# A decoder layer on eight cores: stacking the first queries with selecting matmuls, a ring of three banks, whole value units, and five splits of maxima on GpSimd

## The chip, the cores and the metric

The kernel runs on the 8 cores of one Trainium2 chip. Each core computes one batch element and exchanges nothing with the others. The time is device microseconds of the slowest core: 166.14 us is the median of three runs (165.58 to 166.48).

## The reference, cut to what matters

Each core has T = 512 tokens of width D = 256. One decoder layer is computed in float32:

```python
x = layernorm(x + linear_attention(x))        # elu+1 features, 16 heads of 16
q, k, v = x @ Wq.T + bq, ctx @ Wk.T + bk, ctx @ Wv.T + bv      # 16 heads of 16
x = layernorm(x + softmax(q k^T / 4) v @ Wo.T + bo)            # cross attention
x = layernorm(x + moe_ffn(x))                 # 4 experts (LoRA), the 2 best of them
```

The change lies in the cross attention and in the work that leads up to it.

## The kernel before, in words

**Exact scores from bfloat16.** The scores of cross attention are made of bfloat16 products. q and k are each split into three bfloat16 parts (`q_part`, `k_part`), and six products of parts are stacked as 6 x 16 = 96 rows (`ROWS`) of the tiles `QS` and `KS`, one slot per head, so that one matmul over 96 rows gives the float32 score of a head. The parts lie with features and heads mixed over partitions; the stacked tiles need 16 features on 16 neighbouring partitions. This regrouping is done by DMAs on SP's queue: `stack_K` (L343, six of 256 KB) and `stack_Q` (L349, twelve of 128 KB, six for each of two chunks of 128 features). Chunk 0 holds heads 0 to 7.

**Maxima.** For the softmax, the row maxima of the scores are found first. There are 4 groups of 4 heads, with 4 tiles of 128 queries per head: 64 tiles (`max_scores`, L1072, matmul at L1085), each 128 queries x 512 keys in one PSUM bank. VectorE takes the negative maximum of each (`row_max`, L762, L767). The banks are `MX` = (4, 5), taken in turn. The first six tiles (`EARLY`) do not wait for the stacked queries: they multiply float32 `q2` by a copy of k in which all but one head is zero (`kmask`, made on ScalarE at L554 with `headmask` and `headbias`), matmul at L1077.

**Splits and rows.** After each 8 tiles (half a group, k = 0 to 7) the maxima are split into three bfloat16 parts (`split_max`, L770: cast, subtract, cast, subtract, each on 128x8 elements, all on VectorE). TensorE transposes them (`max_rows`, L1088, L1095, eight transposes) into bank `MB` = 7, and ScalarE (VectorE for k = 7) copies them into three more rows of `QS` (`rows_copy`, L567, line L516). These rows are waited for by the scores proper.

**The loop.** 32 pairs p, each two heads of 128 keys x 512 queries (`scores`, L1105, L1112), go into banks 0 to 3; ScalarE takes the exponential (L591); `values` (L1116, L1124) multiplies float32 probabilities by V, four heads in four column groups of the array, into bank `OB` = 6. A unit of values is 4 heads x 128 keys; 16 units. Units 0 to 11 are issued in halves of 256 queries, one half per pair, from p = 6. Between them TensorE issues the maxima of later groups (`MAX_TILES`): 12 tiles ahead of the loop, 3 in each of the first four pairs and then 2. `out_rows`, `att2_columns` and `max_rows` share bank 7 (`take_MB`).

**Orders.** Every engine's order is written out by hand; all waits are on semaphores. TensorE's order: latent and q projections, kv, the linear attention's context (L1014), half of the first cross key projection (L1019, line L976), the attention product (L1025), the other halves between the transposes (L1028 to L1037), the output projection and V (L984), the normed x transposed, the query projection of chunk 0 (L970), tiles of maxima, the loop, the output projection and the feed-forward part. GpSimd's order from the maxima on: the q parts of chunk 1 (L450 to L454), four operations on `loraB` (L461 to L464), six DMAs of it (L466), then five pieces of feed-forward weights, two operations each (L470, L472).

Of the kernel before, what the change touches and what calls it, by code (L numbers as in the profile page):

```python
# [41 lines left out]
MB = 7  # L42

# [4 lines left out]
EARLY = 6  # L48
MAX_LEAD = 12
MAX_STEP = (3, 3, 3, 3) + (2,) * 28  # L50
# [4 lines left out]
for _p in range(NG * GH * 2):  # L55
    _first = MAX_TILES[-1][2] if MAX_TILES else MAX_LEAD
    MAX_TILES.append((_first, _first + (2 if _p < 4 else 1), _first + MAX_STEP[_p]))

VALUES_LAG = 6
OUT_AFTER = (15, 26, 31, None)  # L60
PROBS = 6
# [7 lines left out]
def decoder_layer(nc, d):  # L69
# [28 lines left out]
    with ExitStack() as ctx:  # L98
# [14 lines left out]
        headmask = sb("headmask", [P, HL])  # L113
        headbias = sb("headbias", [P, HL])
# [39 lines left out]
        with ExitStack() as early:  # L154
# [20 lines left out]
            kmask = kexp[:, :, :].rearrange("p j n -> p (j n)").rearrange("p (h t) -> p h t", t=T)  # L175
            kv = sb_early("kv", [P, NT, KV])
            ctxbd = sb_early("ctxbd", [P, C, P + HL])
            zden = sb_early("zden", [P, NT, C, HL])
            kf = sb_early("kf", [P, C, T])
# [47 lines left out]
        QS_in = [sem(f"QS_in{c}") for c in range(C)]  # L227
        w_o2_in = sem("w_o2_in")
# [9 lines left out]
        mask_ready, bias_ready = sem("mask_ready"), sem("bias_ready")  # L238
# [27 lines left out]
        kmask_ready, q2_ready = sem("kmask_ready"), sem("q2_ready")  # L266
        nm_step, nm_split = sem("nm_step"), sem("nm_split")
        rows_done, rows_ready = sem("rows_done"), sem("rows_ready")
# [19 lines left out]

        EARLY_HEADS = -(-EARLY // NT)

        X2T_BANK = (OB, MX[1])

        LAST_BANK = (MB, SC[1] + 1)

# [17 lines left out]
        SETUP_IDENT, SETUP_MASK, SETUP_V, SETUP_K, SETUP_ALL = 4, 7, 8, 9, 14  # L312
# [12 lines left out]
        def _(sp):  # L325
# [17 lines left out]
            def stack_K(part, signal):  # L343
                sp.wait_ge(signal, C)
                for t in range(NTERM):
                    if K_PART[t] == part:
                        sp.dma_start(KS[t * DH:(t + 1) * DH, :, :], k_part[part][:, :, :]).then_inc(KS_in, 16)

            def stack_Q(c, part, signal, count):  # L349
                sp.wait_ge(signal, count)  # L350
                for t in range(NTERM):
                    if Q_PART[t] == part:
                        sp.dma_start(QS[t * DH:(t + 1) * DH, c:H:C, :], q_part[part][:, c, :]).then_inc(QS_in[c], 16)  # L353
# [15 lines left out]
            sp.wait_ge(QS_in[1], 16 * NTERM)  # L369
            sp.wait_ge(mx_free, EARLY)  # L370
# [11 lines left out]
        def _(pool):  # L382
# [7 lines left out]
            for m in (ident, identb):  # L390
# [8 lines left out]
                                         pattern=[[DH, HL], [0, DH]], channel_multiplier=-1))  # L399
            step(nc.gpsimd.memset(V[:, :, :, DH:2 * DH], 1.0))  # L400
# [36 lines left out]
            pool.wait_ge(KS_in, 16 * NTERM)  # L437
# [11 lines left out]
            pool.wait_ge(q2_ready, C)  # L449
# [7 lines left out]

            pool.wait_ge(loraB_in, 16)
# [9 lines left out]
            for i, (raw, high, low, arrived) in enumerate(PIECES[:POOL_PIECES]):  # L468
                pool.wait_ge(arrived, 16)
# [25 lines left out]
        def _(act):  # L495
# [50 lines left out]
            act.wait_ge(aT_done, 1)  # L546
            copy(attT[:, 0, :], ps[:, 6, :]).then_inc(attT_act, 1)
            K_high(1, 5)
            K_mid(0)
            K_mid(1)  # L550

            act.wait_ge(bias_ready, 1)
            for j in range(EARLY_HEADS):
                nc.scalar.activation(kmask[:, j, :], ps[:, 0, :], ACT.Identity, bias=headbias[:, j:j + 1],  # L554
                                     scale=headmask[:, j:j + 1]).then_inc(kmask_ready, 1)
# [4 lines left out]
            def Q_high(c, bank):  # L560
                act.wait_ge(Q_done, c + 1)
                nc.scalar.activation(q2[:, c, :], ps[:, bank, :], ACT.Identity, bias=b_q2[:, c:c + 1])\
                    .then_inc(q2_ready, 1)
                nc.scalar.activation(q_part[0][:, c, :], ps[:, bank, :], ACT.Identity, bias=b_q2[:, c:c + 1])\
                    .then_inc(qhi_ready, 1)

            def rows_copy(k):  # L567
# [3 lines left out]
                     ps[ROWS:MROWS, MB, :].bitcast(BF16).rearrange("p (j t) -> p j t", t=T)).then_inc(rows_ready, 1)  # L571
# [7 lines left out]
            def att2T_copy(c):  # L579
                act.wait_ge(a2T_done, c + 1)  # L580
                copy(att2T[:, c, :], ps[:, MB, :]).then_inc(a2T_ready, 1)

            Q_high(0, 0)
            rows_copy(0)
            for p in range(PAIRS):
# [7 lines left out]
                if p == 1:  # L593
                    Q_high(1, OB)
                for n, k in ROWS_AFTER_TILE.items():
                    if p == pair_of(n):
                        rows_copy(k)
# [49 lines left out]
        def _(dve):  # L647
# [34 lines left out]
            def q_sum(c):  # L682
# [5 lines left out]
            dve.wait_ge(setup_pool, SETUP_IDENT)  # L688
            nc.vector.reduce_sum(headmask[:, :], ident[:, :].rearrange("p (d s) -> p s d", s=HL), AX_X)\
                .then_inc(mask_ready, 1)  # L690
            dve.wait_ge(cols_in, 16)
            dve.wait_ge(mask_ready, 1)
            nc.vector.tensor_scalar(headbias[:, :], headmask[:, :], b_k2[:, 0:1], None, ALU.mult).then_inc(bias_ready, 1)  # L693

# [5 lines left out]


            dve.wait_ge(setup_pool, SETUP_MASK)
# [9 lines left out]
            def K_rest(c, bank):  # L712
                dve.wait_ge(khi_ready, c + 1)
                nc.vector.scalar_tensor_tensor(kf[:, c, :], ps[:, bank, :], b_k2[:, c:c + 1], k_part[0][:, c, :], ALU.add,
                                               ALU.subtract).then_inc(kr_ready, 1)

# [28 lines left out]
            K_rest(0, 0)  # L745
            K_rest(1, 5)
# [630 lines left out]
```

## Time and profile before

| | |
|---|---|
| time, three runs | 165.58, 166.14, 166.48 us |
| profiled execution | core 1, the slowest, first to last instruction 165.2 us; the trace has no other time of it, the median is 0.94 us above this span |
| spans of the eight cores | 160.5 to 165.2 us |
| busy, share of the span | TensorE 87%, VectorE 67%, ScalarE 44%, GpSimd 38% |
| mean granted clock of core 1 | 0.962 |
| costliest groups | L767 row maxima 42.9 us on VectorE; L591 exponentials 32.7 us on ScalarE; L1085 23.6 us, L1124 20.1 us and L1112 19.7 us on TensorE |

The stages of core 1, by start times in its trace: start to 27.6 us the linear attention; to 39 us its projection, layer norm, V and the first query projection; 39 to 57.3 us the maxima ahead of the loop; 57.3 to 118.7 us the loop and its last values; then the output projection, the gates and the feed-forward part to 165.2 us.

A busy matmul is a pipelined one whose end is modelled, so that TensorE's 87% is no statement that it is full; what matters is what ends each wait.

### The profile page before, as it was taken

Reading aid. Unit: us, or ns where it says so; the run is one execution under the profiler, and the core shown is the slowest. Engines: PE = TensorE matmul, PEld = TensorE weight load, DVE = VectorE, ACT = ScalarE, POOL = GpSimd, SP = SyncE. Lnnn points to the kernel's source line nnn. Section 1 sums busy time; section 2 is a strip of 40 time slices with the busy share of each in tenths; the row PEclk is TensorE's granted clock in tenths of the full one; section 3 lists DMA queues with packets and bytes.
Section 4 is the critical chain, followed back from the end, with each engine's and each line's share of the span. In section 5 each row is a group of like instructions: output and inputs, shape, how many; then the busy total and the mean of one; then the engine's idle time right before and its main releaser. Section 6 shows DMA issues by size and latency. Waiting matters only on the chain.

```text
span 165.2 us, 2363 instructions; the slowest of 8 cores (160.5 to 165.2 us)
## 1 busy us (share of the span) xinstructions
PE 143.6 (87%) x869; PEld 74.0 (45%) x869; DVE 110.3 (67%) x253; ACT 72.1 (44%) x100; POOL 62.4 (38%) x73
## 2 busy tenths in 40 slices
PE   6599899999907998997798999999997998999910
PEld 2134566863302433331323333333573995689910
DVE  2064757854826489979788979538457184999891
ACT  3017406533000269774466687976313503655011
POOL 6974300740170007039999300000004600499432
PEclk9999999999995699999779999999999999999997
DMA  5996000899980004979400000000000000000003
GB/s 120 197 309 218 0 0 4 124 121 116 117 95 0 0 0 88 123 138 326 146 18 6 0 0 4 0 0 0 4 2 0 4 0 0 0 0 4 0 0 127
DMA packets 7417, 9.96 MB, mean 60 GB/s; under 512 B 1085, under 2 KB 5181, under 8 KB 7406
## 3 DMA queue, kind: packets, MB, share of 16 engines
q1 hardware_dynamic: 6510, 8.76, 27.7%
q10 hardware_dynamic: 704, 0.86, 2.1%
q0 software_dynamic: 192, 0.20, 0.5%
q8 instruction: 7, 0.11, 0.3%
q14 instruction: 4, 0.03, 0.1%
HBM read 5.94 MB, written 0.52 MB: 39 GB/s over the span
## 4 chain that ended last, share of the span: by engine, by line
PE 63%; DVE 18%; DMA 8%; ACT 3%; SPq 2%; POOL 2%; issue 2%; POOLq 0%; ACTq 0%; DVEq 0%
PE ps L1124 10%; PE ps L1085 8%; PE ps L1112 7%; PE ps L1231 7%; PE ps L1253 6%; DVE nm L767 5%; DMA w_dq<-in_attn_Wdq 4%; DMA QS<-q_part 4%; PE ps L976 3%; PE ps L991 3%; PE ps L970 3%; PE ps L1095 3%; DVE stats L655 3%; SPq L353 2%; PE ps L1149 1%
## 5 line engine op out<-in xcount | busy, mean ns | idle before, releaser
L767 DVE TENSOR_REDUCE nm<-ps 128x1 f32<-128x512 f32 x64 | 42.9, 687 | 13.7 <-PE ps L1085 12.5
L591 ACT ACTIVATE prob<-ps 128x1024 f32<-128x1024 f32 x32 | 32.7, 1024 | 13.3 <-PE ps L1112 12.6
L1085 PE MATMUL ps<-KS,QS 96*128 96x512 bf16 x58 | 23.6, 417 | 6.8 <-DMA QS<-q_part 4.4
L1124 PE MATMUL ps<-prob,V 128*32 128x256 f32 x256 | 20.1, 402 | 0.3 <-DVE O L849 0.3
L1112 PE MATMUL ps<-QS,KS 99*128 99x512 bf16 x64 | 19.7, 389 | 0.0
L411 POOL TENSOR_TENSOR rstd<-vareps,half 128x2 f32<-128x2 f32 x6 | 4.5, 751 | 39.6 <-DVE vareps L661 39.6
L1085 PEld LDWEIGHTS ps<-KS,QS 96*128 96x128 bf16 x58 | 5.7, 100 | 24.8 <-DVE nm L767 14.7
L487 POOL TENSOR_TENSOR hid_part<-prob,hid_part 128x512 fp32r<-128x512 f32 x7 | 11.9, 1736 | 11.5 <-ACT hid_part L516 11.5
L516 ACT ACTIVATE QS<-ps 3x1024 bf16<-3x1024 bf16 x7 | 7.1, 1017 | 20.2 <-PE ps L1095 20.2
L991 PE MATMUL ps<-warm 128*128 128x512 bf16 x41 | 13.7, 460 | 1.3 <-DVE warm L648 1.3
L1253 PE MATMUL ps<-w_out_part,hid_part 128*128 128x256 f32 x96 | 12.5, 289 | 0.0
L1231 PE MATMUL ps<-x2T_part,w_i_part 128*128 128x256 f32 (+1 forms) x72 | 12.5, 327 | 0.0
L1253 PEld LDWEIGHTS ps<-w_out_part,hid_part 128*128 128x128 f32 x96 | 12.0, 189 | 0.3
L1124 PEld LDWEIGHTS ps<-prob,V 128*32 128x32 f32 x256 | 5.6, 109 | 12.3 <-issue 8.1
L1231 PEld LDWEIGHTS ps<-x2T_part,w_i_part 128*128 128x128 f32 x72 | 10.2, 190 | 1.2 <-issue 0.2
L944 DVE TENSOR_TENSOR prob<-prob,O 128x512 f32<-128x512 f32 x8 | 7.8, 974 | 0.3
L1112 PEld LDWEIGHTS ps<-QS,KS 99*128 99x128 bf16 x64 | 5.5, 99 | 5.0 <-issue 1.9
L512 ACT ACTIVATE x<-x,shift,rstd 128x256 f32<-128x256 f32 x4 | 2.4, 600 | 12.0 <-POOL shift L415 12.0
L991 PEld LDWEIGHTS ps<-warm 128*128 128x128 bf16 x41 | 4.4, 112 | 6.8 <-issue 3.5
L401 POOL MEMSET KS<- 3x8192 bf16 x1 | 6.9, 6919 | 0.1
L693 DVE TENSOR_SCALAR headbias<-headmask,cols 128x8 f32<-128x8 f32 x1 | 2.5, 2485 | 6.2 <-DMA cols<-in_cols 6.2
L1095 PE MATMUL ps<-identb,nm_part 128*3 128x128 bf16 x64 | 5.3, 230 | 1.5 <-DVE nm_part L789 1.3
(181 smaller groups left out, 227.3 us busy)
## 6 DMA issues: line engine op xcount, KB each, us to landing
KS<-k_part SPq DMA_DIRECT2D x6, 256.0 KB, 8.3
QS<-q_part SPq DMA_DIRECT2D x12, 128.0 KB, 5.4
w_i<-in_ffn_WiT SPq DMA_DIRECT2D x1, 1024.0 KB, 5.9
w_out<-in_ffn_WoT SPq DMA_DIRECT2D x1, 1024.0 KB, 8.9
xT<-in_xT SPq DMA_DIRECT2D x2, 256.0 KB, 5.3
ctxT<-in_ctxT ACTq DMA_DIRECT2D x1, 512.0 KB, 11.6
x<-in_x SPq DMA_DIRECT2D x1, 512.0 KB, 11.1
out<-x SPq DMA_DIRECT2D x2, 256.0 KB, 2.1
```

Of the source, the lines that this page charges most:

```text
L487: nc.gpsimd.tensor_tensor(hid_part[1][:, f % HID, :], hid[:, f, :], hid_part[0][:, f % HID, :].bitcast(F32), ALU.subtract).then_inc(hid_lo, 1)
L516: return nc.scalar.activation(dst, src, ACT.Copy)
L591: nc.scalar.activation(prob[:, u % PROBS, 2 * i:2 * i + 2, :], ps[:, SC[p % 2]:SC[p % 2] + 2, :], ACT.Exp, scale=SCALE).then_inc(exp_done, 1)
L767: nc.vector.reduce_max(nm[:, g % 2, t, j:j + 1], ps[:, MX[n % 2], :], AX_X, negate=True)\
L944: nc.vector.tensor_tensor(hid[:, f, :], hid[:, f, :], t2[:, f % 2, :], ALU.add).then_inc(h_ready, 1)
L991: nc.tensor.matmul(ps[:, bank, :], warm[:, 0:P], warm[:, :], start=True, stop=True)
L1085: nc.tensor.matmul(ps[:, MX[n % 2], :], QS[0:ROWS, slot(g, j), chunk(t)], KS[0:ROWS, slot(g, j), :], start=True, stop=True).then_inc(mx_do ...
L1095: last = nc.tensor.transpose(ps[ROWS:MROWS, MB, :].bitcast(BF16)[:, a * T + t * P:a * T + (t + 1) * P], nm_part[:, g % 2, t, :, 2 * i + a] ...
L1112: last = nc.tensor.matmul(ps[:, SC[p % 2] + a, :], KS[0:MROWS, head, chunk(kt)], QS[0:MROWS, head, :], start=True, stop=True)
L1124: last = nc.tensor.matmul(ps[32 * j:32 * j + 32, OB, queries], V[:, kt, GH * g + j, :], prob[:, u % PROBS, j, queries], start=(kt == 0 and ...
L1231: nc.tensor.matmul(ps[:, f % Z, ts], w_i_part[w][:, c * F + f * P:c * F + (f + 1) * P], x2T_part[a][:, c, ts], start=(n == 0 and c == 0 an ...
L1253: last = nc.tensor.matmul(ps[:, Z + j // 2, (j % 2) * D:(j % 2 + 1) * D], hid_part[a][:, f % HID, chunk(j)], w_out_part[w][:, f * D:(f + 1 ...
```

## The change

- The key projections of both chunks (`w_k2`) move ahead of the linear attention's context on TensorE. VectorE's `K_rest` and ScalarE's `K_high`, `K_mid` move ahead with them.
- The weights' columns are in another order on the host (`by_feature`), so that each group of 4 heads lies on 64 partitions of a chunk. `stack_K` becomes twelve DMAs of half size. `stack_Q` for chunk 0 carries group 1 only (six of half size), for chunk 1 twelve of half size.
- The queries of group 0 are stacked without a DMA: for each head three selecting matmuls (`pick_part`, one per part, into the same bank) and a copy by ScalarE from PSUM to `QS` (`pick_copy`). The selecting matrices `pick` are made by GpSimd at the start: three memsets and six copies.
- `kmask`, `headmask`, `headbias` and the six float32 tiles go; ScalarE's `q2` copy of chunk 0 goes too. The pads `keep_warm(SC[1], ...)` ahead of and between the first maxima go.
- Banks 4, 5 and 7 form a ring shared by the maxima, the rows, `out_rows` and `att2_columns`: an entry waits for the release of the third before it.
- 10 tiles ahead of the loop, 3 in each of the first six pairs, then 2. The query projection of chunk 1 follows tiles 5 and 7, ahead of the loop.
- A unit of values is issued whole, 512 queries, at even pairs.
- The splits k = 2 to 6 go from VectorE to GpSimd: the first ahead of the work on `loraB`, the others between the weight pieces.

```diff
-EARLY = 6
-MAX_LEAD = 12
-MAX_STEP = (3, 3, 3, 3) + (2,) * 28
+MAX_LEAD = 10
+MAX_STEP = (3,) * 6 + (2,) * 26
+RING = (MX[0], MX[1], MB)
...
+            def pick_copy(j):
+                act.wait_ge(picked, j + 1)
+                copy(QS[0:ROWS, slot(0, j), :], ps[0:ROWS, PICK_BANK[j], :]).then_inc(pick_ready, 1)
...
+            split_max(2)
             pool.wait_ge(loraB_in, 16)
...
             for i, (raw, high, low, arrived) in enumerate(PIECES[:POOL_PIECES]):
+                if i in (0, 1, 3, 4):
+                    split_max((3, 4, None, 5, 6)[i])
...
             project(6, w_q, xT, chunk(1), q_done)
-
+            pe.wait_ge(ctxT_in, 16)
+            pe.wait_ge(w_k2_in, 16)
+            project(0, w_k2, ctxT, chunk(0), K_done)
+            pe.wait_ge(q_exp, 1)
+            project(5, w_k2, ctxT, chunk(1), K_done)
...
+            def pick_part(j, part):
+
+                ins = nc.tensor.matmul(ps[0:ROWS, PICK_BANK[j], :], pick[part][:, j, :], q_part[part][:, 0, :],
+                                       start=(part == 0), stop=(part == NSPLIT - 1))
...
+            def take(kind, at, released, count):
+
+                if len(taken) >= len(RING):
+                    pe.wait_ge(*taken[-len(RING)])
...
-                if n == EARLY:
-                    pe.wait_ge(KS_in, 16 * NTERM)
+                bank = take("max", n, mx_free, n + 1)
+                if n == 0:
+                    pe.wait_ge(KS_in, 16 * 2 * NTERM)
+                if g == 0 and t == 0:
+                    pe.wait_ge(pick_ready, j + 1)
+                if n == GH * NT:
                     pe.wait_ge(QS_in[0], 16 * NTERM)
...
-                pe.wait_ge(nm_split, k + 1)
+                pe.wait_ge(*split_of(k))
...
                 if 0 <= v < 2 * (UNITS - KT):
-                    values(v // 2, (v % 2,))
+                    if v % 2 == 0:
+                        values(v // 2)
```

## Rows read from the trace of the kernel before

**Rows 1.** The page: TensorE's granted clock in 40 slices of the span, in tenths.
```profile
PEclk9999999999995699999779999999999999999997
```

**Rows 2.** The chain that ended last, 38 to 50 us: start us, us, what.
```profile
38.95 0.69 ACT qT L562
...
44.06 5.96 DMA QS<-q_part
```

**Rows 3.** The timeline, 0 to 36 us: start us, us, engine, line, what.
```profile
19.07 2.05 PE L1014 MATMUL ps<-kv 128*128 128x129 f32 x16 [0.66 <-DVE kv L679]
...
24.01 1.88 PE L976 MATMUL ps<-ctxT,w_k 128*128 128x512 f32 x4
...
27.59 3.69 PE L984 MATMUL ps<-w_o,attT 128*128 128x256 f32 x16
...
28.38 4.51 SPq L347 DMA_DIRECT2D KS<-k_part  x6
...
32.63 0.20 POOL L415 TENSOR_TENSOR shift<-nmean,rstd 128x2 f32<-128x2 f32 x1
```

**Rows 4.** The timeline, 36 to 66 us.
```profile
40.25 0.75 DVE L804 SCALAR_TENSOR_TENSOR qexp<-ps,cols,q_part 128x512 f32<-128x512 f32 x1 [2.07 <-ACT q_part L564]
...
41.53 0.42 DVE L808 CAST q_part<-qexp 128x512 bf16<-128x512 f32 x1
...
42.46 0.68 DVE L811 TENSOR_TENSOR q_part<-qexp,q_part 128x512 bf16<-128x512 f32 x1
...
44.59 0.76 POOL L438 MEMSET stack<- 128x800 bf16 x1 [9.05 <-DMA KS<-k_part]
...
50.16 1.01 PE L1085 MATMUL ps<-KS,QS 96*128 96x512 bf16 x2 [4.38 <-DMA QS<-q_part]
...
52.11 0.17 DVE L780 CAST nm_part<-nm 128x8 bf16<-128x8 f32 x1
...
52.81 1.34 DVE L767 TENSOR_REDUCE nm<-ps 128x1 f32<-128x512 f32 x2
...
57.34 0.60 PE L1112 MATMUL ps<-QS,KS 99*128 99x512 bf16 x2
```

**Rows 5.** Groups by line and form: busy us, mean ns, idle before.
```profile
L516 ACT ACTIVATE lowS<-ps 99x512 bf16<-99x512 bf16 x1 | 0.6, 597 | 6.4 <-PE ps L1311 6.4
```

**Rows 6.** The timeline, 66 to 94 us.
```profile
70.26 0.61 PE L1095 MATMUL ps<-identb,nm_part 128*3 128x128 bf16 x8
...
70.91 1.02 ACT L516 ACTIVATE QS<-ps 3x1024 bf16<-3x1024 bf16 x1 [0.63 <-PE ps L1095]
...
72.69 1.03 POOL L461 CAST loraB_part<-loraB 16x1024 bf16<-16x1024 f32 x1 [6.77 <-DMA loraB<-in_ffn_BT]
...
77.59 1.68 DVE L789 TENSOR_TENSOR nm_part<-nm,nm_part 128x8 bf16<-128x8 f32 x1
...
79.41 0.61 PE L1095 MATMUL ps<-identb,nm_part 128*3 128x128 bf16 x8 [1.30 <-DVE nm_part L789]
79.55 3.08 POOL L466 DMA_DIRECT2D lora_k<-loraB_part  x6 [0.31 <-POOL loraB_part L464]
```

**Rows 7.** Busy us (x instructions) by stretch: PE, PEld, DVE, ACT, POOL, granted clock, DMA, GB/s.
```profile
50.00:57.00 7.00, 6.48 (x21) 2.33 (x22) 3.92 (x9) 1.02 (x1) 0.00 (x0) 0.51 0.00 0
...
79.40:84.40 5.00, 4.99 (x32) 1.44 (x32) 3.30 (x6) 3.06 (x3) 4.77 (x8) 0.66 0.23 67
```

**Rows 8.** The chain that ended last, 98 to 115 us.
```profile
98.09 0.43 PE ps L1112 x2
98.74 0.57 PE ps L1124 x8
...
99.63 0.43 PE ps L1112 x2
...
112.92 0.70 DVE O L849
113.67 1.07 PE ps L1124 x16
```

More of the change, by code:

```diff
@@ L178, in decoder_layer @@
             zden = sb_early("zden", [P, NT, C, HL])
+            pick = [sb_early(f"pick{i}", [P, GH, ROWS], BF16) for i in range(NSPLIT)]
             kf = sb_early("kf", [P, C, T])
@@ L310, in decoder_layer, with split_of, in_ring @@
         ROWS_AFTER_PAIR = {LAST_ROWS: HALVES - 1}
-        SETUP_IDENT, SETUP_MASK, SETUP_V, SETUP_K, SETUP_ALL = 4, 7, 8, 9, 14
+        def split_of(k):
+            return (nm_split, AT_ONCE.index(k) + 1) if k in AT_ONCE else (nm_pool, k - 1)
+        RING_ORDER = []
+        def in_ring(first, last):
+            for n in range(first, min(last, TILES)):
+                RING_ORDER.append(("max", n))
+                if n in ROWS_AFTER_TILE:
+                    RING_ORDER.append(("rows", ROWS_AFTER_TILE[n]))
+        in_ring(0, MAX_LEAD)
+        for p in range(PAIRS):
+            in_ring(MAX_TILES[p][0], MAX_TILES[p][2])
+            if p in ROWS_AFTER_PAIR:
+                RING_ORDER.append(("rows", ROWS_AFTER_PAIR[p]))
+            if p in OUT_AFTER:
+                RING_ORDER.append(("out", OUT_AFTER.index(p)))
+            if p == COLUMNS_AFTER:
+                RING_ORDER.append(("columns", 0))
+        RING_BANK = {what: RING[at % len(RING)] for at, what in enumerate(RING_ORDER)}
+        SETUP_IDENT, SETUP_MASK, SETUP_PICK, SETUP_V, SETUP_K, SETUP_ALL = 4, 7, 16, 17, 18, 23
         PIECES = [(raw[:, i:i + 512], part[0][:, i:i + 512], part[1][:, i:i + 512], arrived)
@@ L399, in _ @@
                                          pattern=[[DH, HL], [0, DH]], channel_multiplier=-1))
+            for i in range(NSPLIT):
+                step(nc.gpsimd.memset(pick[i][:, :, :], 0.0))
+            by_head = ident[:, 0:P // 2].rearrange("p (d j) -> p j d", j=GH)
+            for t, part in enumerate(Q_PART):
+                step(nc.gpsimd.tensor_copy(pick[part][:, :, t * DH:(t + 1) * DH], by_head))
             step(nc.gpsimd.memset(V[:, :, :, DH:2 * DH], 1.0))
@@ L550, in _ @@
             K_mid(1)
[L552 to L555, printed above, removed]
+            act.wait_ge(aT_done, 1)
+            copy(attT[:, 0, :], ps[:, 6, :]).then_inc(attT_act, 1)
             for h in range(2):
@@ L577, in out_copy @@
                 copy(O[:, g % 2, :], ps[:, OB, :]).then_inc(o_copied, 1)
-            def att2T_copy(c):
-                act.wait_ge(a2T_done, c + 1)
-                copy(att2T[:, c, :], ps[:, MB, :]).then_inc(a2T_ready, 1)
             Q_high(0, 0)
+            for j in range(GH):
+                pick_copy(j)
+            Q_high(1, OB)
+            nc.scalar.activation(q2[:, 1, :], ps[:, OB, :], ACT.Identity, bias=b_q2[:, 1:2]).then_inc(q2_ready, 1)
             rows_copy(0)
@@ L798, in maxima @@
                             split_max(done, step)
-                    elif done >= 0 and done not in AT_ONCE and 1 <= since <= 4:
-                        split_max(done, since - 1)
             dve.wait_ge(qhi_ready, 1)
@@ L1114, in scores, with values @@
                 last.then_inc(sc_done, 1)
-            def values(u, halves=(0, 1)):
+            def values(u):
                 g, kt = u // KT, u % KT
@@ L1204, in _ @@
             pe.wait_ge(mx_free, TILES)
+            pe.wait_ge(att2_ready, NG - 1)
             project_out(0, 0)
```

192 lines of the change are left out of this document (95 added, 97 removed).

## The prediction

> **What bounds the kernel now.** I read the page's clock line first, then the chain of waits for the places where the end is set by something other than a working TensorE, and last the timeline around these places. Three stand out. (1) The first query projection ends at 38.95 us, and the first matmul on stacked queries starts at 50.16; the chain in between is a DMA of 5.96 us behind its issues [rows 2, 4]. The six early tiles are over well ahead, so TensorE sits idle for 4.38 us, and its clock is then 0.51 of full speed, the 1.2 GHz level, from 50 to 57 us [rows 1, 7]. (2) In the loop, at pair 11, TensorE waits 1.30 us for the last step of a split of maxima (k = 3), an operation of 0.17 us elsewhere [rows 4] that here took 1.68 us and ended at 79.27, as GpSimd's last operation on loraB did (79.55 - 0.31 = 79.24) [rows 6]. Behind it the clock is 0.66 on average for 5 us [rows 7]. (3) Otherwise the loop is TensorE's: a pair takes 99.63 - 98.09 = 1.54 us [rows 8], against two maxima of 1.34 us together on VectorE [rows 4].
>
> **Term a, the key projections ahead of the context.** Four float32 matmuls over 512 columns show 1.88 us, the last drain included [rows 3]; start to start it is about 0.43 each, so eight are 3.44 us. Before, they lay in gaps while VectorE worked, and cost nothing. Now they stand ahead of the context (L1014), which waited 0.66 us for VectorE [rows 3]; this wait covers part of them. The chain from there to L984 (19.07 to 27.59) has no key work on it and keeps its 8.52 us. Cost: 3.44 - 0.66, rounded down for the projection's own drain, +2.6 us. Bounds: +2 (the gaps close a little) to +3.4 (the 0.66 is no cover). In return the stacked keys come earlier: the issues began at 28.38 and all had landed by 44.59, 16.2 us later [rows 3, 4]. With the first high parts done near 22.7 they are there by 38.9; as twelve half-size DMAs perhaps some us later, with room until 45 us. So that wait stays hidden.
>
> **Term b, from the query projection to the first scores.** Before: 57.34 - 38.95 = 18.4 us [rows 2, 4]. Now, in series: the high part on ScalarE 0.70 (the row of 0.69 for q2 is the nearest, and q2 itself is gone) [rows 2]; VectorE's three steps 0.75 + 0.42 + 0.68 and 0.10 between them, 1.95 [rows 4]; the last selecting matmul, about 0.43; its copy 0.60 (99x512 from PSUM to SBUF took 597 ns) [rows 5]; the first tile until VectorE starts, 0.43; eight row maxima at 0.66, 5.3 [rows 4]; the split, 52.81 - 52.11 = 0.70 [rows 4]; transposes and row copy, 70.26 to 71.93, 1.67 [rows 6]; semaphores 0.1. Sum 11.9. The other selecting matmuls (12 in all, a score tile's price each) and copies lie beside VectorE's work; two projection halves of 0.9 us each lie beside maxima, covered by the three banks at full clock. Gain 6.5 us, less term a: the first scores move from 57.34 to 53.4, 3.9 us earlier. Unknown: the clock. TensorE now has short pauses instead of one of 4 us, and the pads are gone; I take the full 2.4 GHz. If it falls to 1.2, the projections and transposes cost 1 to 2 us more here, and in the first six pairs TensorE (some 3 us a pair) takes over from VectorE (2.0). A second unknown: GpSimd's q parts of chunk 1 now fall near the first split, at 51 to 52 us. By the pattern of [rows 6] a split step can be held up to 1.1 us.
>
> **Term c, pairs 0 to 10 and the split k = 3 on GpSimd.** Ten tiles are ahead instead of twelve, but VectorE is the pace here: tile 10 starts 0.85 after the first scores, fourteen tiles at 0.66 and one split bring tile 23 to +10.9 us. Then GpSimd runs in order: split k = 2, the four loraB operations (72.69 to 79.24, 6.55), a wait of 0.31 and the six DMA issues 3.08 [rows 6], and only then split k = 3. For one split on GpSimd no row exists; one subtraction of 128x2 took 0.20 us there [rows 3], VectorE's split 0.70. From below 0.8 us; from above four times 0.6 = 2.4. I take 1.4, nearer the small row, with waits between dependent steps. So split 3 is ready 1.4 + 6.55 + 3.39 + 1.4 = 12.7 us after tile 23. TensorE gets to its transposes fourteen tiles after tile 23: four at VectorE's pace and five pairs at 1.5, some 9.3 us. **It stands about 3.4 us.** Behind the wait stand all tiles and scores of pair 11 and, with them, ScalarE. The transposes start at 53.4 + 10.9 + 12.7 = 77.0; before it was 79.41 [rows 6]: 2.4 us of the 3.9 are left. The later splits have pieces of 1.9 us ahead of them and five to six tiles of room; I cost them at nothing, and at 1 us each if GpSimd's steps are at their upper bound.
>
> The Trainium skill (SBUF — State Buffer, the shared port pair) says that VectorE and GpSimd hold a common pair of ports exclusively for a whole instruction. The trace agrees: the 1.68 us operation ends 0.03 us after GpSimd's. By that rule alone the five moved splits free VectorE of every such hold, pair 11 has no wait, and the time would be my sum less the 3.4 us of wait and less the clock behind it, 161.7 - 3.4 - 2.3 = 156.0. I go by the wait in GpSimd's own order instead, which comes out of rows 6.
>
> **Term d, the clock behind that wait.** Before, a mean clock of 0.66 over 5 us cost 5 x 0.34 = 1.7 us behind the wait [rows 7], and split steps held by GpSimd's pieces some 0.6 more (an estimate: less than half the excess of the 1.68 us row, as a piece is shorter than a loraB step). Now the holds are gone, but TensorE idles longer, nearer to the 4.38 us of [rows 4], behind which stood 7 us at 0.51 [rows 7]. Half a clock for 3.4 us (as in the 5 us at 0.66) to 7 us loses 1.7 to 3.5. I take 2.3: no change; bounds -0.6 and +1.2, and -2.3 if the clock holds.
>
> **Term e, whole value units.** A half takes 0.57, a whole unit of two halves back to back 1.07 [rows 8]. One matmul over 512 float32 columns in two passes of 0.43, four at once, is 0.86 plus the 0.14 that a half has above its 0.43: 1.0. Twelve units in the loop save 0.14 each; those after pair 11, where TensorE sets the pace, 9 x 0.14 = 1.3; ScalarE's exponentials hide about 0.4 of it after pair 23. The last four save 0.07 each, 0.3. Unit 11 is also finished one pair earlier, so VectorE's copy (112.92, 0.70 us) no longer stands in front of the values of the last group [rows 8]: 0.8. Together -2.0; bounds 0 (a whole unit costs two halves and the copy only moves) and -2.8. Banks held by rows or outputs in the ring are free again before the third tile after them needs them (a row copy of 1.02 us against 1.5 us for two tiles).
>
> **Sum** on the profiled core: 165.2 - 2.4 + 0 - 2.0 = 160.8 us span. The median is 0.94 above that execution's span, which gives 161.7 us, 4.4 less than 166.14. The parts removed ahead (kmask copies, headbias, q2) were in idle time of their engines; GpSimd's nine new set-up operations, some 3 us, end before its next input at 14.5 us.
>
> **Rivals.**
> - B, the wait at pair 11 costs little: GpSimd's steps at their lower bound and the clock holds. For it: the first wait of 1.30 us left only a mean 0.66. Then 161.7 less 1.2 (two splits at 0.8) less 2.0 of the clock: 158.5.
> - C, the clock falls already between selecting matmuls and the first pairs. For it: TensorE works only about half the time from 41.5 to 53 us (twelve selecting matmuls and ten tiles at 0.22, two halves at 0.9 and the transposes); against: the selecting matmuls and projections are close together. It costs 2 us: 163.7. The Trainium skill (TensorE: Matmul & The Clock Gate, What's actually happening) states that the throttled state is the default and activity releases it; the clock of rows 7 behind the idle stretch agrees, and by that rule C is the case to fear where pads are removed.
> - D, slower: GpSimd becomes the pace of the maxima. Each split there behind loraB and the pieces comes late, at k = 3 with 2.4 us a split (+2), and at k = 4, 5 and 6 TensorE stands 1 us and loses its clock again, 1 us each. That is 161.7 + 2 + 3 x 2 = 169.7, and 166.7 where the clock holds behind the three. It decides from about 2.5 us per split. Against: small operations there are fractions of a us.
> - E, no change: term a is as dear as 3.4, values save nothing, the wait takes 4.5 us: 161.7 + 0.8 + 2.0 + 1.1 = 165.6.
>
> **Chances.** Forecast 0.50, B 0.17, C 0.18, E 0.07, D 0.08. The forecast's own range is 160.1 to 163.4. What a measurement of this kernel can tell from no change is 0.5%, 0.8 us. The range that holds eight in ten takes in part of B and C: 159.0 to 165.0. Faster 0.85, within 0.5% 0.07, slower 0.08.
>
> **What would show it.** L1014 near 21.7 us and the query projection's end near 41.5; no wait of L1085 for a DMA; first L1112 at 53 to 54; a wait of L1095 for GpSimd of 2.5 to 4.5 us, near 74 to 77, with a clock below 0.8 behind it; L1124 near 1.0 us a unit; no VectorE operation on 128x8 longer than 0.3 us after 60 us. A first L1112 after 55, or waits for GpSimd at three or more splits, would make the forecast wrong; a full clock to the end of the loop would make it too high.

## The result and the profile after

The changed kernel took 171.04 us, the median of four executions (170.94 to 173.17); the kernel before, run by turns with it on the same chip, took 165.86 (164.58 to 166.48). The ratio is 1.031, its 95% interval 1.023 to 1.039: slower by 3%. Forecast were 161.7 us, and 159.0 to 165.0 as the range.

The page of the profiled execution (core 5), in whole lines: span, busy time, TensorE's granted clock in 40 slices of the span (in tenths), and the group of the maxima (busy us, mean ns | idle before, releaser):

```profile
span 169.2 us, 2131 instructions; the slowest of 8 cores (159.7 to 169.2 us)
PE 149.3 (88%) x741; PEld 77.5 (46%) x741; DVE 99.6 (59%) x231; ACT 71.5 (42%) x101; POOL 67.3 (40%) x102
PEclk9969999988888888888888888888888888888885
...
L812 DVE TENSOR_REDUCE nm<-ps 128x1 f32<-128x512 f32 x64 | 40.9, 686 | 17.7 <-PE ps L1130 17.2
```

VectorE needs 40.9 us for its 64 maxima where it needed 42.9, and its longest idle time is for tiles of TensorE. But the clock line, 9 for nearly the whole span before [rows 1], has an 8 in every slice but the last from a fifth of the span on. The spans and mean clocks by core say the same:

```profile
core 0: 162.5 us, clock 0.944
core 1: 162.7 us, clock 0.962
core 2: 168.6 us, clock 0.832
core 3: 169.2 us, clock 0.832
core 4: 169.0 us, clock 0.837
core 5: 169.2 us, clock 0.831
core 6: 159.7 us, clock 0.967
core 7: 162.9 us, clock 0.943
```

All cores run the same program. Four are done after 159.7 to 162.9 us, four after 168.6 to 169.2. The time is that of the slowest core, so one such pair is enough to set it. All four executions of the changed kernel had two or three pairs like this. In stretches on core 2 (busy us and count of each engine, then the clock, DMA share, GB/s):

```profile
core 2: us, PE busy (x) PEld busy (x) DVE busy (x) ACT busy (x) POOL busy (x), PEclk, DMA share, GB/s
20.00:22.00 2.00, 2.00 (x17) 1.76 (x16) 0.42 (x1) 1.21 (x2) 0.14 (x1) 1.00 0.00 0
22.00:24.00 2.00, 1.07 (x9) 0.88 (x9) 1.43 (x5) 0.10 (x1) 1.02 (x1) 1.00 0.58 141
24.00:26.00 2.00, 1.38 (x12) 1.20 (x12) 1.40 (x6) 0.53 (x1) 1.20 (x2) 1.00 1.07 115
26.00:28.00 2.00, 1.28 (x8) 0.81 (x8) 1.22 (x4) 0.23 (x1) 0.00 (x0) 1.00 1.06 114
...
32.00:34.00 2.00, 2.00 (x11) 1.75 (x10) 1.90 (x8) 0.06 (x1) 0.90 (x2) 0.98 1.11 115
34.00:36.00 2.00, 2.00 (x9) 1.67 (x8) 1.34 (x7) 0.54 (x1) 1.13 (x2) 0.81 0.79 88
```

From 34 us, in the middle of the float32 projection of V, the granted clock is 0.81. On cores 2, 3 and 5 it stays there until TensorE's last matmul; core 4 falls to 0.50 on the way, from 53 to 57 us, and comes back to 0.81 and not to 1.00. That is a third level between the two the prediction reckoned with: 0.81 of 2.4 GHz is 1.94 GHz. The Trainium skill (TensorE: Matmul & The Clock Gate, Seeing it yourself) tells of a peak-current limiter that takes a whole die to 13/16 of the clock once three of its cores run dense matmuls, and holds it while the load lasts. The trace agrees on the level (13/16 is 0.8125). It does not on the whole die: cores 2 and 3 are at 0.83, cores 0 and 1 beside them at 0.94 and 0.96. In every low execution of the kernels with the keys ahead it came in the pairs 0-1, 2-3, 4-5, 6-7, and which pairs changed from one to the next.

On the four cores without the 0.81 the forecast's own steps can be read. Core 6 (start us, us, engine, line, what):

```profile
19.18 1.95 PE L1059 MATMUL ps<-kv 128*128 128x129 f32 x16
...
50.95 0.59 PE L1157 MATMUL ps<-QS,KS 99*128 99x512 bf16 x2 [1.20 <-ACT QS L572]
...
73.69 0.61 PE L1140 MATMUL ps<-identb,nm_part 128*3 128x128 bf16 x8 [2.42 <-POOL nm_part L509]
```

A core's times count from its own first instruction, and the context (L1059) begins at 19.18 here and at 22.09 on core 1, so these starts are compared from the context on. The first scores stand 31.8 us behind it, on cores 0 and 7 too; before it was 57.34 - 19.07 = 38.3 [rows 3, 4]. On core 1 it is 33.2 us (22.09 to 55.26), as the clock there falls to 0.50 behind the rests of 24 to 31 us:

```profile
30.00:36.00 6.00, 5.62 (x18) 4.71 (x19) 2.42 (x9) 0.08 (x1) 0.17 (x1) 0.72 1.07 113
```

That is 6 x 0.28 = 1.7 us of clock. The profiles of all eight other runs with the keys ahead and nothing in the rests have such a fall to 0.50 between 26 and 36 us, on one to four cores; no profile with the keys back or with rests filled, described below, has one there.

### The profile page after: what moved, and what is told of

It is laid out like the page before. It is cut to its first block, busy times and chain, and to the rows that moved or that the text cites. A ratio compares the mean times of both kernels' runs of the same rounds, so it can differ in the third digit from the quotient of the medians.

```text
span 169.2 us, 2131 instructions; the slowest of 8 cores (159.7 to 169.2 us)
## 1 busy us (share of the span) xinstructions
PE 149.2 (88%) x741; PEld 77.3 (46%) x741; DVE 99.8 (59%) x231; ACT 71.6 (42%) x101; POOL 67.3 (40%) x102
## 4 chain that ended last, share of the span: by engine, by line
PE 66%; DVE 13%; POOL 8%; ACT 5%; DMA 4%; issue 3%; POOLq 0%; ACTq 0%; DVEq 0%
PE ps L1167 9%; PE ps L1280 8%; PE ps L1157 7%; PE ps L1302 7%; PE ps L1011 6%; DVE nm L812 6%; PE ps L1130 5%; PE ps L1025 5%; DMA w_dq<-in_attn_Wdq 4%; PE ps L1140 3%; PE ps L1046 2%; POOL lora_k L520 2%; PE ps L1191 2%; PE ps L1017 2%; PE ps L1103 2%
## 5 line engine op out<-in xcount | busy, mean ns | idle before, releaser
L812 DVE TENSOR_REDUCE nm<-ps 128x1 f32<-128x512 f32 x64 | 40.8, 685 | 17.7 <-PE ps L1130 17.2
L1157 PE MATMUL ps<-QS,KS 99*128 99x512 bf16 x64 | 22.0, 436 | 1.2 <-ACT QS L572 1.2
L1167 PE MATMUL ps<-prob,V 128*32 128x512 f32 x128 | 20.0, 707 | 1.0 <-ACT O L572 0.6
L446 POOL TENSOR_TENSOR rstd<-vareps,half 128x2 f32<-128x2 f32 x6 | 4.5, 752 | 40.9 <-DVE vareps L713 40.9
L543 POOL TENSOR_TENSOR hid_part<-prob,hid_part 128x512 fp32r<-128x512 f32 x7 | 10.3, 1477 | 15.3 <-ACT hid_part L572 15.3
L1302 PE MATMUL ps<-w_out_part,hid_part 128*128 128x256 f32 x96 | 14.2, 314 | 0.0
L1280 PE MATMUL ps<-x2T_part,w_i_part 128*128 128x256 f32 (+1 forms) x72 | 14.1, 355 | 0.0
L572 ACT ACTIVATE QS<-ps 3x1024 bf16<-3x1024 bf16 (+1 forms) x11 | 9.2, 863 | 11.5 <-PE ps L1140 8.9
L1032 PE MATMUL ps<-warm 128*128 128x512 bf16 x35 | 12.1, 475 | 1.2 <-DVE warm L700 1.2
L572 ACT ACTIVATE hid_part<-prob 128x512 fp32r<-128x512 f32 x7 | 4.4, 633 | 6.2 <-PE ps L1302 4.4
L1167 PEld LDWEIGHTS ps<-prob,V 128*32 128x32 f32 x128 | 2.8, 113 | 9.4 <-issue 4.6
```

Of the source, the lines that this page charges most:

```text
L543: nc.gpsimd.tensor_tensor(hid_part[1][:, f % HID, :], hid[:, f, :], hid_part[0][:, f % HID, :].bitcast(F32), ALU.subtract).then_inc(hid_lo, 1)
L572: return nc.scalar.activation(dst, src, ACT.Copy)
L812: nc.vector.reduce_max(nm[:, g % 2, t, j:j + 1], ps[:, RING_BANK["max", n], :], AX_X, negate=True)\
L1032: nc.tensor.matmul(ps[:, bank, :], warm[:, 0:P], warm[:, :], start=True, stop=True)
L1157: last = nc.tensor.matmul(ps[:, SC[p % 2] + a, :], KS[0:MROWS, head, chunk(kt)], QS[0:MROWS, head, :], start=True, stop=True)
L1167: last = nc.tensor.matmul(ps[32 * j:32 * j + 32, OB, :], V[:, kt, GH * g + j, :], prob[:, u % PROBS, j, :], start=(kt == 0), stop=(kt == K ...
```

## The experiments

Kernels of one group ran on one chip, by turns with the kernel before. "Low" is an execution in which some core has a mean clock under 0.87. Its time is that of the cores at 0.81, whatever else is in the kernel, so low medians are not compared with others.

### First group: parts undone

**Key projections back in the gaps.** The changed kernel with only this part as it was before.

```diff
-            project(0, w_k2, ctxT, chunk(0), K_done)
-            pe.wait_ge(q_exp, 1)
-            project(5, w_k2, ctxT, chunk(1), K_done)
...
+            project_half(0, w_k2, ctxT, chunk(0), 0, K_done)
...
+            project_half(0, w_k2, ctxT, chunk(0), 1, K_done)
+            project_half(5, w_k2, ctxT, chunk(1), 0, K_done)
...
+            project_half(5, w_k2, ctxT, chunk(1), 1, K_done)
```

> The changed kernel with the key projections back where they were (halves between the steps of the linear attention, with ScalarE's and VectorE's key parts in their old order); all else as changed. Theory A: the granted clock of 0.81, which four cores showed from about 33 us to the end, is brought on by the denser TensorE work before it, that is by the key projections ahead of the context. Then no core is at 0.81 here, and the time is about 162 us (first scores near 53 us on the core that was slowest before: the first tile then waits for the keys' DMAs, near 45 us). Theory B: another part or the chip brings it on: then cores stand at 0.81 from 30 to 40 us here too, and the time stays at 168 to 171 us.

Measured: 161.97 us, ratio 0.975 (0.972 to 0.978), none of 4 low. That is near the forecast's 161.7, but the forecast had the 2.6 us of term a in it, which are out here. In exchange the first tile now waits for the keys' DMAs, 1.1 us on core 1, and on seven of the eight cores the clock falls to 0.50 behind that, 1.7 us of clock each.

**Key projections ahead, nothing else.** The kernel before with the same lines moved the other way.

> The kernel before with only the key projections (and ScalarE's and VectorE's key parts) moved ahead of the context. Theory A: a pair or more of cores falls to 0.81 near 33 us and stays there; the time is 170 us or more. Theory B: no core is at 0.81 for long; the time is that of before plus the 2.6 us of the linear attention's delay, less what earlier keys give back, 167 to 168.5 us.

Measured: 167.02 us, 1.009 (1.005 to 1.012), none of 10 low. Moving them costs 1.4 us by itself, without the low level. Some of this is clock: in this trace four cores fall to 0.50 near 26 to 32 us.

**Split k = 3 ahead of the DMA issues,** on top of the keys back: behind the four operations on `loraB` and ahead of their six DMA issues.

```diff
+            split_max(3)
...
-                if i in (0, 1, 3, 4):
-                    split_max((3, 4, None, 5, 6)[i])
+                if i in (1, 3, 4):
+                    split_max((None, 4, None, 5, 6)[i])
```

> As e1_keys_back, with the split k = 3 on GpSimd ahead of the six loraB DMAs instead of behind them. If the wait of TensorE at the transposes of k = 3 is the queue on GpSimd, they start about 3.1 us earlier than in e1_keys_back on a core with a full clock, the clock drop behind them is shorter or gone, and the time is 2.5 to 4 us less. Rival: VectorE's maxima or ScalarE's exponentials are right behind, and less than 1 us is gained.

Measured: 157.70 us, 0.949 (0.945 to 0.953). It takes 4.3 us off the 161.97: the wait and the clock behind it. With the keys back alone, seven cores lose 1.7 us of clock behind this wait and one loses 3.4; here none of the eight falls below 1.00 there. What TensorE waited for in the loop on core 1, first with the keys back alone, then here (there the first line is the whole wait at k = 3; the columns are us in total, times, longest us):

```profile
PE ps L1141 <- POOL nm_part L509: 2.4, 1, 2.4
...
PE ps L1168 <- ACT O L572: 1.1, 2, 0.6
...
PE ps L1168 <- DVE O L890: 0.5, 1, 0.5
```

```profile
PE ps L1169 <- ACT O L573: 1.1, 2, 0.6
PE ps L1169 <- DVE O L891: 0.5, 1, 0.5
```

The 2.4 us for GpSimd are gone, and nothing took their place.

**Values in halves again,** keys back:

```diff
-                    if v % 2 == 0:
-                        values(v // 2)
+                    values(v // 2, (v % 2,))
```

> As e1_keys_back, with the values in half units again, one half per pair up to pair 29. If whole units save 0.14 us each and the copy of the third group's output comes a pair earlier, this is 1.5 to 2.5 us slower than e1_keys_back. Rival: ScalarE and VectorE hide it, within 0.5 us of e1_keys_back.

Measured: 162.28 us, 0.974 (0.968 to 0.979), against 161.97 with whole units: no difference.

### Second group: is the result the kernel's?

**The changed kernel again,** word for word, on another chip.

> The changed kernel as it is, once more, since the first measurement of it (171.0 us, clock 0.81 on four cores) and the four runs of before beside it need not be of the chip on which e1_keys_back and e2_keys_alone ran. Theory A, now: keys ahead and the rest together bring the 0.81 on, neither alone does: then cores stand at 0.81 from about 33 us here too and the time is 169 to 173 us. Theory B: the 0.81 belonged to that measurement's chip or hour: then no core is at 0.81, the first scores come 2.3 us later relative to the context than in e1_keys_back, and the time is e1_keys_back plus about 1 to 2.6 us, 163 to 165 us.

Measured: 163.78 us, 0.986 (0.982 to 0.991), none of 13 low. The same text that was 3% slower is 1.4% faster here. Yet the 0.81 is in its trace, for a while (core 1):

```profile
18.00:20.00 2.00, 2.00 (x12) 1.42 (x11) 0.75 (x1) 0.93 (x2) 0.30 (x1) 0.82 0.00 0
...
30.00:32.00 2.00, 2.00 (x9) 1.71 (x8) 1.64 (x5) 0.00 (x0) 0.00 (x0) 0.81 1.07 115
...
34.00:36.00 2.00, 2.00 (x12) 1.72 (x12) 1.06 (x6) 0.32 (x2) 1.41 (x4) 1.00 0.01 0
```

It sets in at 18 us, not 34, and ends at 33 us while TensorE is at work without a pause. The traces of the first group and the next kernel have such short stretches between 16 and 36 us too, on some or all cores, keys back or ahead. They cost little beside the lasting level: here cores 0 to 3 have it for some 15 us, cores 4 to 7 for some 5, and the median spans of the two groups are 161.4 and 160.0 us.

**Split k = 3 early with the keys ahead.**

> The changed kernel (keys ahead) with only the split k = 3 put ahead of the six loraB DMAs. Theory A: as e5, 0.81 from about 33 us, since nothing before 33 us differs; 168 us or more. Theory B: e3_split3_early plus 1 to 2.6 us, 159 to 160.5 us.

Measured: 158.55 us, 0.959 (0.953 to 0.965), none of 4 low.

**The five splits back on VectorE,** keys back.

> As e1_keys_back, with the five splits back on VectorE, spread between maxima as before. If GpSimd's queue is what costs at k = 3, and VectorE's held steps cost about the same, it is within 1 us of e1_keys_back. If the held steps are worse (up to 2 us each against loraB's steps), it is 1 to 2.5 us slower; against e3_split3_early it is 4 us or more slower in either case.

Measured: 163.84 us, 0.983 (0.978 to 0.989), none of 11 low. With them on GpSimd it was 0.975 (0.972 to 0.978) in the first group and 0.979 (0.972 to 0.986) in the fourth: a gain of 0.4 to 0.8% that the intervals do not separate from none. The trace shows why so little: on VectorE too a split makes TensorE wait. Core 1, from 58 us on:

```profile
PE ps L1140 <- DVE nm_part L831: 2.7, 2, 1.7
```

On core 0 the third step of that split starts at 63.05, takes 1.68 us instead of 0.16, and ends at 64.73, GpSimd's operation on loraB at 62.58 + 2.12 = 64.70. The move to GpSimd exchanged one wait for another; only the early place of split 3 took it away.

### Third group: load, and the best version

**The changed kernel, third time,** and **a denser one**: five more float32 matmuls over 512 columns, with unused results, in TensorE's rests between 20 and 38 us.

```diff
+            pe.wait_ge(kr_ready, 1)
+            extra(1)
             pe.wait_ge(ctx_ready, 1)
...
+            extra(2)
...
+            extra(1)
             pe.wait_ge(attT_act, 1)
...
+            extra(1)
```

The first stands ahead of the context product, two behind it, one ahead of L1025 and one behind V.

> The changed kernel as it is, a third time, beside e9_dense. Theory B (the 0.81 belonged to the chip and hour of the first measurement, not to the kernel alone): no core at 0.81 and 163 to 165 us, as e5_changed_again had 163.8. Theory A' (the changed kernel brings it on, but only on some chips): on a chip where it comes, cores 0.81, 168 us or more, and the kernel before beside it without it.

> The changed kernel with five extra float32 matmuls on real data (w_k2 and ctxT into a free bank, results unused) in TensorE's pauses of the linear attention and behind V, between 20 and 38 us; each is 0.86 us and mostly beside a wait. If a denser TensorE in this stretch is what brings the 0.81 on, two or more cores fall to it near 33 us, and the time is 168 us or more. If not, the clock is as in e8_changed_third, and the time 0 to 2 us above it.

Measured: 171.58 us, 1.035 (1.023 to 1.048), 4 of 4 low, on the chip of the second group, where it had been 0 of 13. The chip alone does not decide. The denser kernel beside it: 163.13 us, 0.990 (0.985 to 0.995), none of 10 low. The theory that more float32 work brings the level on fell here: of the two kernels with the keys ahead, the denser was the one free of it.

**Output copies a pair earlier** (ScalarE's at p = 8g + 12 instead of 13, VectorE's at 28 instead of 29), on top of keys back and split 3 early.

> As e3_split3_early (157.7 us), with the copies of the values' output one pair earlier (after pairs 12 and 20 on ScalarE, 28 on VectorE instead of 13, 21, 29), as whole units end a pair earlier. TensorE's waits of values for these copies (0.6, 0.5 and 0.5 us in e3) should go: 0.8 to 1.6 us less than e3, 156.1 to 156.9. Rival: the exponential behind the copy comes later by 0.6 us and takes it back: within 0.4 us of e3.

Measured: 156.57 us, 0.947 (0.940 to 0.954), none of 4 low: the fastest version, 5% under the kernel before. All that TensorE waited for from 58 to 115 us, on core 6:

```profile
PE ps L1169 <- DVE O L891: 0.5, 1, 0.5
```

The 1.1 us that the values waited for ScalarE's copies are gone from the trace; the 0.5 us for VectorE's copy are as before, though it too comes a pair earlier. The medians agree with that (157.70 - 156.57 = 1.1), but they are of two groups, and by the ratios (0.949 and 0.947) it is 0.3 us: against split 3 early the gain is not measured.

**Half units with split 3 early.**

> As e3_split3_early, with the values in half units, one per pair. Without the wait at k = 3 that can hide it, a unit costs 1.14 instead of 1.00 us: up to 1.3 us slower than e3 where TensorE sets the pace. Rival, after e1 and e4 (161.97 and 162.28 us): the waits for the copies that whole units bring (1.6 us in e3) eat the gain: within 0.5 us of e3, either way.

Measured: 157.45 us, 0.953 (0.945 to 0.961), against 157.70 with whole units. Again no difference that the intervals show, now without the wait at k = 3 that could have hidden one. Beside it, in the same group, whole units with the early copies took 156.18 to 156.68 us in four executions, and this one 157.18 to 157.59: whole units gain 0.9 us once ScalarE's copies come early.

### Fourth group: which part brings the low level

> The changed kernel as it is, first of four in one sequence on one chip; e15_changed_fifth is the same text, last of the four. So far 8 of its 21 executions stood at 0.81 from 33 to 36 us on, all 4 of one sequence and all 4 of another, and none of 13 in a third. Theory P (the chip and the hour decide): e12 and e15 show the same, both with 0.81 or both without. Theory L (it is drawn anew each time the program is loaded): they can differ, and all executions within each agree. With 0.81 about 171 us, without 163 to 165.

> The kernel before with the key projections ahead (as e2_keys_alone, 167.0 us, no 0.81 in 10 executions). If the key projections' place is what makes the 0.81 possible, it may show here with the same clock from about 33 us on, 171 us or more; without it 166.5 to 168.

> As e1_keys_back (162.0 us, no 0.81 in 4 executions). If only kernels with the keys ahead can fall to 0.81, none here; 161.5 to 162.5 us. If any kernel with the other parts can, it may show here, 167 to 170 us.

> The same text as e12_changed_fourth, last of the four. Theory P: as e12. Theory L: can differ from e12.

Measured, on one chip by turns: the changed kernel 170.93 us with 3 of 4 low and 171.28 with 6 of 6; keys ahead alone 175.83 with 4 of 4; the changed kernel with the keys back 161.89, ratio 0.979 (0.972 to 0.986), none of 4; the kernel before 165.88, none of 7. The move of the key projections is enough to bring the low level on in a sequence where it comes at all, and without it the level stays away.

### Fifth group: which rests

The changed kernel as it is; with three of the five extra matmuls, those around the context product (20 to 25 us); and with the two others, ahead of L1025 (near 28 us) and behind V (near 36).

> The changed kernel as it is, the measure for the two beside it. Where it stands low here (some cores at a granted clock of 0.81 from about 34 us to the end), the time is about 171 us and the two others tell something; where it does not, it is 162 to 164 us and they tell nothing on the clock. In the traces so far the 0.81 sets in while the float32 work before 36 us runs on all cores; the theory is that it is the steps of load there (TensorE resting for 0.6 to 0.9 us and starting again on float32, on all cores at about the same time), the rival is the amount of float32 work.

> The changed kernel with three extra float32 matmuls over 512 columns (their result is not used) in the rests around the context product, 20 to 25 us, none later. If the steps of load before 28 us are what brings the low level on, it stays away (162 to 164 us, no core below 0.9) while the kernel beside it shows it. If the steps between 28 and 36 us do, or if the amount of float32 work does, it shows the low level as often as the kernel beside it, at 171 us or more.

> The changed kernel with two extra float32 matmuls over 512 columns (their result is not used), one in the rest ahead of the output projection of the linear attention (near 28 us) and one behind V (near 36 us), none earlier. If the steps of load just ahead of where the low level sets in bring it on, it stays away here (162 to 164 us) and not with the early ones. If only the amount of work counts, both show it, 171 us or more.

Measured: as it is 170.94 us, 6 of 6 low; early rests filled 162.38 us, 0.985 (0.978 to 0.991), none of 4; late rests filled 170.58 us, 6 of 10 low, and in these only one pair of cores where the kernel as it is mostly had three. So filling the rests between 20 and 25 us, ten us before the level sets in, takes it away, and filling the later ones does so at most in part. That the place decides is likely, not shown: the late filling is two matmuls and not three, and if both kernels had the same rate, 6 low executions spread at random over the 14 would leave these 4 without one 7 times in 100. In stretches, as it is (core 4), then with the early rests filled (core 1):

```profile
20.00:22.00 2.00, 1.07 (x9) 0.88 (x8) 1.36 (x5) 0.00 (x0) 1.16 (x1) 1.00 0.44 123
22.00:24.00 2.00, 1.58 (x14) 1.38 (x12) 1.30 (x6) 0.63 (x1) 1.20 (x2) 1.00 1.09 122
24.00:26.00 2.00, 1.24 (x8) 0.84 (x8) 1.27 (x5) 0.03 (x1) 0.00 (x0) 1.00 1.04 109
26.00:28.00 2.00, 1.17 (x6) 1.05 (x6) 0.69 (x1) 0.57 (x1) 0.00 (x0) 1.00 1.08 113
...
34.00:36.00 2.00, 1.91 (x11) 1.30 (x11) 0.73 (x2) 1.20 (x2) 0.75 (x3) 0.81 0.03 4
```

```profile
20.00:22.00 2.00, 1.92 (x11) 1.10 (x10) 1.27 (x5) 0.08 (x1) 1.15 (x1) 1.00 0.47 123
22.00:24.00 2.00, 2.00 (x17) 1.76 (x16) 1.30 (x5) 0.63 (x1) 1.10 (x2) 1.00 1.07 119
24.00:26.00 2.00, 2.00 (x12) 1.23 (x10) 1.37 (x5) 0.00 (x0) 0.10 (x2) 1.00 1.08 115
26.00:28.00 2.00, 1.17 (x7) 0.88 (x6) 0.69 (x1) 0.60 (x1) 0.00 (x0) 1.00 1.07 111
...
34.00:36.00 2.00, 1.75 (x13) 1.12 (x12) 0.74 (x2) 1.03 (x2) 0.99 (x5) 1.00 0.06 8
```

The DMA share is the same in both, 1.04 to 1.09 from 22 to 28 us, so the keys' transfers, which the move also brings forward, do not bring the level on by themselves. With the keys back (fourth group, core 4) the key halves themselves fill the same steps of the program, and the transfers come later:

```profile
20.00:22.00 2.00, 2.00 (x13) 1.20 (x11) 1.41 (x5) 0.42 (x1) 0.00 (x0) 1.00 0.00 0
22.00:24.00 2.00, 1.92 (x17) 1.89 (x17) 0.65 (x4) 0.00 (x0) 0.00 (x0) 1.00 0.00 0
24.00:26.00 2.00, 2.00 (x9) 0.99 (x8) 1.92 (x6) 0.69 (x1) 0.00 (x0) 1.00 0.00 0
```

**All low executions, by kernel.** In each group that has a low kernel, the others ran beside it.

| kernel | low, of executions |
|---|---|
| changed, six sequences in order | 4 of 4, 0 of 13, 4 of 4, 3 of 4, 6 of 6, 6 of 6 |
| keys ahead alone, two sequences | 0 of 10, 4 of 4 |
| keys ahead, split 3 early | 0 of 4 (beside the 0 of 13) |
| changed, rests filled: all; early; late | 0 of 10; 0 of 4; 6 of 10 |
| the seven runs with keys back | 0 of 35, 12 of them beside a low kernel |
| before, in the five groups | 2 of 69 |

## Why the prediction was wrong

The forecast was faster; the measurement is slower. Step by step:

**Term a, the failed step.** It priced the move of the key projections by the time they take in series, and said that in the gaps they "cost nothing". What they gave there had no price: they kept TensorE at work through the rests of the attention's chain. With them gone from there TensorE works 5.1 of 8 us between 20 and 28 us (fifth group, core 4 of the kernel as it is: 1.07 + 1.58 + 1.24 + 1.17) where with the halves there it works 5.9 of the first 6, and on some pairs of cores the clock goes to 0.81 from 34 us on. The price is the difference between cores of one execution: 168.6 to 169.2 us against 159.7 to 162.9, some 6 to 9.5 us. That the move brings the low level on is shown (keys alone 4 of 4, keys back 0 of 4, in one group), and so is that filling the early rests takes it away (0 of 4 beside 6 of 6, and 0 of 10 beside 4 of 4 with all filled). The series price itself was near. On core 2 the context starts 20.38 - 16.95 = 3.43 us behind the first of the eight key matmuls, forecast 3.44:

```profile
16.95 3.60 PE L1011 MATMUL ps<-ctxT,w_k 128*128 128x512 f32 x8
20.38 1.95 PE L1059 MATMUL ps<-kv 128*128 128x129 f32 x16
```

The move alone costs 1.4 us in the end, not 2.6, though the clock's falls to 0.50 behind the rests, which term a did not have either, are in it; what gave the difference back was not followed.

**The clock behind it.** "I take the full 2.4 GHz" had one alternative, 1.2 GHz, in rival C and in term d. The level that decided was neither. In the trace before there is no row of it, so its size could not have come from there. The Trainium skill's rule on the limiter (TensorE: Matmul & The Clock Gate, Seeing it yourself) would have given a slower rival: TensorE at 0.81 for the rest of the program. I had drawn on that page of the Trainium skill for its two levels and passed over the third. The rule taken at its word would also have slowed the kernel before, and only 2 of 69 of its executions were low. Rival C's own fall, to 0.50 in the first pairs, came on some cores and was not what decided. On core 0, one of the four without the 0.81:

```profile
52.00:59.00 7.00, 6.55 (x16) 2.34 (x17) 3.64 (x6) 2.35 (x3) 1.72 (x2) 0.51 0.33 103
```

That is 7 x 0.49 = 3.4 us of clock; core 7 loses 1.7 there, cores 1 and 6 nothing.

**Term b held, and term c nearly, on the cores left alone.** From the context to the first scores: forecast 53.4 - 21.7 = 31.7 us, measured 31.8 on cores 0, 6 and 7. To the transposes of k = 3: forecast 77.0 - 21.7 = 55.3, measured 54.5 on core 6, and 55.6, 55.9 and 56.8 on cores 7, 1 and 0, which had the falls to 0.50 told above. The wait there was put at 3.4 us and is 2.42 on all four, for the reason given, GpSimd's order (core 6, the last step of split 2, then loraB, then split 3):

```profile
62.46 0.20 POOL L509 TENSOR_TENSOR nm_part<-nm,nm_part 128x8 bf16<-128x8 f32 x1
...
67.01 2.12 POOL L518 TENSOR_TENSOR loraB_part<-loraB,loraB_part 16x1024 bf16<-16x1024 f32 x1
...
69.44 3.08 POOL L520 DMA_DIRECT2D lora_k<-loraB_part  x6 [0.31 <-POOL loraB_part L518]
...
72.51 0.21 POOL L503 CAST nm_part<-nm 128x8 bf16<-128x8 f32 x1
...
73.34 0.20 POOL L509 TENSOR_TENSOR nm_part<-nm,nm_part 128x8 bf16<-128x8 f32 x1
```

A split takes 73.54 - 72.51 = 1.0 us there, where 1.4 was assumed between 0.8 and 2.4. Rival D, which needed 2.5, is out: no later split was waited for. The two splits are 0.8 us shorter than assumed, which is most of the 1.0 by which the wait was overrated. The prediction's own sum for TensorE's side was also wrong: four tiles at 0.66 and five pairs at 1.5 are 10.1 us, not 9.3, which would have made the wait 2.6; the start at 77.0 does not hang on it. The Trainium skill's rule on the shared ports (SBUF — State Buffer, the shared port pair) gave 156.0 us with no wait. The hold itself is real, as the kernel with the splits on VectorE shows (1.68 us, ending 0.03 us behind GpSimd's operation), but the wait in GpSimd's own order is in the trace too.

**Term d** expected the clock behind the wait to cost 2.3 us, as against 1.7 before on core 1. It is either of the two bounds, by the core: 6 x 0.28 = 1.7 us on core 1 (the first line) and about as much on cores 0 and 7, and 8 x 0.43 = 3.4 us on core 6 (the second).

```profile
78.00:84.00 6.00, 6.00 (x29) 2.03 (x30) 2.79 (x5) 3.44 (x4) 4.05 (x8) 0.72 0.00 0
74.00:82.00 8.00, 7.97 (x29) 2.13 (x25) 3.56 (x6) 4.37 (x5) 5.79 (x10) 0.57 0.00 0
```

Before, the eight cores lost between nothing and 5.1 us there, so that no change, as forecast, is what the traces show. Wait and clock on most cores, 2.4 + 1.7 = 4.1 us, are what split 3 early brought (4.3).

**Term e, mis-sized.** Whole value units were to save 2.0 us and save nothing: 161.97 against 162.28 in halves, 157.70 against 157.45. The lower bound, 0, was the right one. The price of a unit was right (1.07 us with the drain, 1.00 to the next start, core 1 below, against two halves of 0.57 [rows 8]); the copies were not. With whole units the values wait 1.1 us for ScalarE's copies of the outputs and 0.5 us for VectorE's. With half units (keys back, core 1) there is no wait for ScalarE's, and for VectorE's only this:

```profile
PE ps L1170 <- DVE O L890: 0.3, 1, 0.3
```

So whole units bring 1.3 us of waits, which is what nine of them save. The 0.8 us that VectorE's copy was to give back were not there to gain: before the change too the values waited 0.3 us for it.

The unit on core 1:

```profile
89.47 1.07 PE L1167 MATMUL ps<-prob,V 128*32 128x512 f32 x8
90.47 0.39 PE L1130 MATMUL ps<-KS,QS 96*128 96x512 bf16 x1
```

**Why the time without the low level still came out near.** The changed kernel took 163.8 us where no core stayed low, and 162.4 with its early rests filled; the forecast was 161.7. Term e's missing 2.0 would make it 163.7, the earlier transposes on core 6 (0.8) and the move's smaller cost (1.4 for 2.6) would take 2.0 off again, and the falls to 0.50 in the first pairs would put up to 3.4 on, by the core. Which of these met on the slowest core was not followed, so the nearness is in part luck. It does not save the prediction: its range left out what was measured, and 0.08 was given to slower, for another cause.

## What to carry to other kernels

Work that lies in the rests of a chain on TensorE was not free to move: with the program on all eight cores, its absence cost the slowest cores more (6 to 9.5 us) than the whole change was to bring (4.4). When matmuls are taken out of a gap, read the busy time of TensorE there before and after, look at every core's granted clock and not only the slowest's, and time the same text in more than one sequence. Look at what stands ahead of an operation that moves to another engine's queue: six DMA issues, 3.08 us, were longer than the wait of 2.42 us that they caused, and putting the operation ahead of them brought 2.6%.

## What the hardware showed that was not expected

- A granted clock of 0.81 that takes pairs of cores while the other pair of the die stays at full, that can last for 15 us (18 to 33 us) and end under full load, or set in at 34 us and last to the end of the program, through rests in which the clock fell to 0.50.
- The same text had it in none of 13 executions of one sequence and in all of another on the same chip. In the two sequences with short early stretches of it (16 to 36 us) one of 86 executions was low, one of the kernel before; in the profiles of low executions no early stretch was seen. Whether an early one protects, or both follow from the state of the chip at that hour, is open. So is why rests that end at 25 to 28 us matter for a level that sets in at 34. What brings it on and a filling that takes it away were shown, not the mechanism.
